# One-hots of the scatter sums made by ScalarE from a column of node numbers instead of by a TensorE product

## What was changed

The turned one-hot is no longer a product. The numbers `1 - relm`, which are `-rel` for an edge of the window and 1 for another, are turned once, at the end of the node phase, by three TensorE transposes into PSUM and one ScalarE instruction into a float32 column per item, `relc`. In the graph phase ScalarE squares `iota + relc` for each item (128 x 128, float32, from SBUF, the column as bias) into `M`, and one step later takes relu of one minus it over the three items at once (128 x 384, in place). The bank's relu now raises `evacuated` itself. `consumed`, which only the early gathers wait for, moves from the turned product to the last of the three products with `xr3`. The identity in bfloat16 and its copy by VectorE are gone, `zero` shrinks from 512 columns to 128, and `unit`, a column of ones, is set by VectorE.

```diff
+            act.wait_ge(rel_ps, 2)
+            nc.scalar.activation(relc[:, :], psI[:, 0:NI], ACT.Copy, bias=1.0, scale=-1.0).then_inc(xlr_sb, 1)
             act.wait_ge(c_in, 64)
+            act.wait_ge(xlr_sb, NW + 1)
...
             for i in range(NW // 2):
                 project(1, i)
+            pe.wait_ge(rel_set, 2)
+            for c in range(CH):
+                last = nc.tensor.transpose(psI[:, c * CI:(c + 1) * CI], relm[:, c, :], ident[0:CI, 0:CI])
+            last.then_inc(rel_ps, 1)
...
-            dve.wait_ge(consts, 5)
-            c(nc.vector.tensor_copy(identb[:, :], ident[:, :]))
...
-                turned = nc.tensor.matmul(psE[:, e, DX:DX + P], mt, identb[:, :], start=True, stop=True)
+                for j in range(3):
+                    last = nc.tensor.matmul(psE[:, e, 0:DX], mt, xr3[:, bass.ds(w * (3 * DX) + j * DX, DX)], start=(j == 0), stop=False)
                 if u == 1:
-                    turned.then_inc(consumed, 1)
-                for j in range(3):
-                    nc.tensor.matmul(psE[:, e, 0:DX], mt, xr3[:, bass.ds(w * (3 * DX) + j * DX, DX)], start=(j == 0), stop=False)
+                    last.then_inc(consumed, 1)
...
+                nc.scalar.activation(L[s % RL][:, u * DX:(u + 1) * DX], psE[:, e, 0:DX], ACT.Relu).then_inc(evacuated, 1)
+
+            def square(s, u):
+
+                i = s * U + u
                 if u == 0 and s >= RM:
                     act.wait_ge(agged, s - RM + 1)
                 if (s, u) == (RM - TS - LS, 0):
                     act.wait_ge(tab_out, 16 * (NB + 1))
-                nc.scalar.activation(L[s % RL][:, u * DX:(u + 1) * DX], psE[:, e, 0:DX], ACT.Relu)
-                nc.scalar.copy(M[:, s % RM, u * P:(u + 1) * P], psE[:, e, DX:DX + P]).then_inc(evacuated, 1)
+                nc.scalar.activation(M[:, s % RM, u * P:(u + 1) * P], iota32[:, :], ACT.Square, bias=relc[:, i:i + 1]).then_inc(placed, 1)
+
+            def place(s):
+
+                act.wait_ge(placed, (U + 1) * (s + 1) - 1)
+                nc.scalar.activation(M[:, s % RM, :], M[:, s % RM, :], ACT.Relu, bias=unit[:, 0:1], scale=-1.0).then_inc(placed, 1)
...
             def copy_alpha(b):
                 act.wait_ge(alpha_ps, b + 1)
+                act.wait_ge(placed, (U + 1) * GPB * (b + 1))
...
                     if s < STEPS and u < items(s):
                         evacuate(s, u)
+                    if u == 0 and 1 <= s <= STEPS:
+                        if s == 1:
+                            act.wait_ge(marked, 3)
+                        place(s - 1)
+                    if s < STEPS:
+                        square(s, u)
```

More of the change, by code:

```diff
@@ L196, in gnn_moe @@
             attb = gsb("attb", [P, DX])
-            identb = gsb("identb", [P, P], BF16)
             srcI = gsb("srcI", [P, NI], I32)
+            relc = gsb("relc", [P, NI])
             G = gsb("G", [P, RG, U * DX])
@@ L241, in node_phase @@
 def node_phase(nc, v):
[L243 to L246, removed]
+    (x, src, dst, Wl, Wr, att, bias, gamma, beta, srcp, dstp, xl_tab, rel_d, ends_d, ident, prow, iota32,
+     xs, xn, xr3, attb, bg, srcI, relc, wrow, wblk, G, M, gathered, relb, rel_in, valid, gd, ends_out, zslot, zset) = (v[k] for k in (
+         "x src dst Wl Wr att bias gamma beta srcp dstp xl_tab rel_d ends_d ident prow iota32 "
+         "xs xn xr3 attb bg srcI relc wrow wblk G M gathered relb rel_in valid gd ends_out zslot zset").split())
     with ExitStack() as ctx:
@@ L298, in node_phase @@
         psE = psT
-        x_in, w_in, c_in, pad_set, src_tab, dst_tab, last_in, src_in, dst_in, xl_out = map(sem, (
-            "x_in", "w_in", "c_in", "pad_set", "src_tab", "dst_tab", "last_in", "src_in", "dst_in", "xl_out"))
+        x_in, w_in, c_in, src_tab, dst_tab, last_in, src_in, dst_in, xl_out = map(sem, (
+            "x_in", "w_in", "c_in", "src_tab", "dst_tab", "last_in", "src_in", "dst_in", "xl_out"))
         consts, dv, rooted, normed, xT_ps, xT_sb, proj, xlr_sb, before_set, t_ps, t_set, rel_set, rel_ps = map(
@@ L349, in _ @@
                 act.dma_start(flat[0:E].rearrange("(a b) -> a b", a=16), a.rearrange("(a b) -> a b", a=16)).then_inc(done, 16)
-                act.wait_ge(pad_set, 2)
+                act.wait_ge(consts, 2)
                 act.dma_start(flat[E:E + EPAD].rearrange("(a b) -> a b", a=1), pad[0:1, i, :]).then_inc(done, 16)
@@ L378, in _ @@
                         nc.scalar.copy(xr3_part(i, 0), xlr[:, 2 * i:2 * i + 2, 1, :]).then_inc(xr_hi, 1)
+            act.wait_ge(rel_ps, 2)
+            nc.scalar.activation(relc[:, :], psI[:, 0:NI], ACT.Copy, bias=1.0, scale=-1.0).then_inc(xlr_sb, 1)
             act.wait_ge(c_in, 64)
+            act.wait_ge(xlr_sb, NW + 1)
         @block.gpsimd
         def _(g):
-            nc.gpsimd.memset(pad[:, 0, :], NPAD - 1).then_inc(pad_set, 1)
-            nc.gpsimd.memset(pad[:, 1, :], 0).then_inc(pad_set, 1)
+            nc.gpsimd.memset(pad[:, 0, :], NPAD - 1).then_inc(consts, 1)
+            nc.gpsimd.memset(pad[:, 1, :], 0).then_inc(consts, 1)
             nc.gpsimd.iota(iotai[:, :], pattern=[[1, NI]], base=0, channel_multiplier=0).then_inc(consts, 1)
@@ L389, in _ @@
             nc.gpsimd.memset(ident[:, :], 0.0).then_inc(consts, 1)
-            g.wait_ge(consts, 4)
+            g.wait_ge(consts, 6)
             nc.gpsimd.affine_select(out=ident[:, :], in_=ident[:, :], compare_op=ALU.not_equal, fill=1.0, base=0,
@@ L410, in _ @@
         def _(pe):
-            pe.wait_ge(consts, 5)
+            pe.wait_ge(consts, 7)
             pe.wait_ge(before_set, 1)
@@ L462, in _ @@
             nc.vector.memset(by_head(attb[:, :])[:, :, HD:HX], 1.0).then_inc(zeroed, 1)
-            dve.wait_ge(consts, 3)
+            dve.wait_ge(consts, 5)
             c(nc.vector.tensor_copy(iotak[:, :], iotai[:, :]))
@@ L534, in _ @@
             c.then(nc.vector.tensor_tensor(valid, clampd[:, :, :], dstF[:, :, :], ALU.is_equal))
-            c.then(nc.vector.scalar_tensor_tensor(out=relm[:, :, :], in0=dstF[:, :, :], scalar=1.0, in1=valid,
-                                                  op0=ALU.add, op1=ALU.mult))
+            nc.vector.scalar_tensor_tensor(out=relm[:, :, :], in0=dstF[:, :, :], scalar=1.0, in1=valid,
+                                           op0=ALU.add, op1=ALU.mult).then_inc(rel_set, 1)
+            dve.wait_ge(rel_set, 2)
             nc.vector.tensor_scalar(rel8[:, :, :], relm[:, :, :], -1.0, None, ALU.add).then_inc(rel8_set, 1)
@@ L553, in graph_phase @@
 def graph_phase(nc, v):
-    (xl_tab, rel_d, tab_d, ends_d, thr_d, ident, identb, prow, bg, xs, xn, xr3, attb, srcI, wrow, wblk, G, M, msg, gathered, relb, rel_in,
+    (xl_tab, rel_d, tab_d, ends_d, thr_d, ident, prow, bg, xs, xn, xr3, attb, srcI, wrow, wblk, G, M, msg, gathered, relb, rel_in, iota32, relc,
      marks, valid, gd, cut, ends_out, zslot, zset, zout, xs_d, agg) = (v[k] for k in (
-         "xl_tab rel_d tab_d ends_d thr_d ident identb prow bg xs xn xr3 attb srcI wrow wblk G M msg gathered relb rel_in "
+         "xl_tab rel_d tab_d ends_d thr_d ident prow bg xs xn xr3 attb srcI wrow wblk G M msg gathered relb rel_in iota32 relc "
          "marks valid gd cut ends_out zslot zset zout xs_d agg").split())
@@ L586, in graph_phase @@
         gcol = sb("gcol", [P, HEADS])
-        zero = sb("zero", [P, 512], BF16)
+        unit = sb("unit", [P, 1])
+        zero = sb("zero", [P, P], BF16)
         one = sb("one", [RB, P])
@@ L604, in graph_phase @@
         folded = sem("folded")
+        placed = sem("placed")
         block = ctx.enter_context(nc.Block())
@@ L760, in _ @@
                         for j in range(NW * D // 512):
-                            nc.tensor.matmul(agg[:, j * 512:(j + 1) * 512], zero[:, 0:P], zero[:, :], start=True, stop=False,
-                                             skip_group_check=True)
+                            nc.tensor.matmul(agg[:, j * 512:(j + 1) * 512], zero[:, :], zero[:, :].unsqueeze(1).broadcast_to([P, 512 // P, P]),
+                                             start=True, stop=False, skip_group_check=True)
                     if 0 <= b < NB:
@@ L1031, in _ @@
             c(V.memset(zero[:, :], 0.0))
+            c(V.memset(unit[:, :], 1.0))
             dve.wait_ge(dv, c.n)
```

## The program it belongs to

```
xl = (x @ W_l).reshape(N, HEADS, HEAD_DIM);  xr = (x @ W_r).reshape(N, HEADS, HEAD_DIM)
e = xl[src] + xr[dst];  e = where(e >= 0, e, 0.2 * e)
score = einsum('ehd,hd->eh', e, att)
alpha = softmax of score over the edges of one dst
agg = segment_sum(alpha[:, :, None] * xl[src], dst)
```

## Where the time went without the edit

| | us |
|---|---|
| median of 3 runs | 867.55 (864.24 to 868.76) |
| the profiled execution's own time | 871.44 |
| its span, first to last instruction | 869.7 |
| granted TensorE clock, mean over the span | 0.907 |
| TensorE matmul busy | 718.2 (83%) |
| VectorE busy | 570.1 (66%) |
| GpSimd busy | 414.7 (48%) |
| ScalarE busy | 355.1 (41%) |

### Its profile

One profiled execution on the slowest core, in us unless ns is written; L12 is line 12 of the kernel. 1 busy time (PEld: TensorE's weight loads), 2 busy tenths in 40 slices (PEclk: granted clock), 3 DMA queues, 4 the chain that ended last, 5 costly groups with the idle time before them and its releaser, 6 DMA issues. The chain is left out here.

```text
span 869.7 us, 14146 instructions
## 1 busy us (share of the span) xinstructions
PE 718.2 (83%) x4135; PEld 489.1 (56%) x4137; DVE 570.1 (66%) x1355; ACT 355.1 (41%) x1248; POOL 414.7 (48%) x403
## 2 busy tenths in 40 slices
PE   4833777898899979898989897987955499999995
PEld 2722445666666756676656575665634255555553
DVE  6652667787878867787768787778697343434333
ACT  1411334554555645564545464556533121121220
POOL 1566666277566766676656676500226011212111
PEclk9965899999999989998999998999855699999998
DMA  4545544143434343434334433282299899999995
GB/s 122 105 120 150 114 119 117 50 114 103 111 98 115 95 114 89 107 97 113 94 105 99 114 97 105 75 163 48 78 410 409 261 327 362 371 370 364 370 387 201
DMA packets 66650, 149.19 MB, mean 172 GB/s; under 512 B 17229, under 2 KB 34589, under 8 KB 66544
## 3 DMA queue, kind: packets, MB, share of 16 engines
q1 hardware_dynamic: 45696, 95.05, 33.3%
q0 software_dynamic: 18288, 50.79, 21.3%
q10 hardware_dynamic: 2592, 2.43, 1.0%
HBM read 133.18 MB, written 15.35 MB: 171 GB/s over the span
## 5 line engine op out<-in xcount | busy, mean ns | idle before, releaser
L144 POOL DMA_INDIRECT G<-xl_tab,srcI x322 | 347.7, 1080 | 189.3 <-issue 80.9
L795 ACT ACTIVATE L<-psE 128x264 f32<-128x264 f32 x322 | 125.6, 390 | 276.3 <-PE psE L706 190.0
L706 PE MATMUL psE<-G,ident 128*128 128x264 f32 x644 | 207.6, 406 | 0.0
L719 PE MATMUL agg<-msg,M 128*128 128x256 f32 x644 | 191.0, 396 | 8.1 <-issue 6.4
L703 PE MATMUL psE<-xr,MT 128*128 x966 | 174.4, 290 | 0.0
L866 DVE TENSOR_TENSOR L<-L,attb 128x792 f32<-128x792 f32 x108 | 105.4, 976 | 82.6 <-ACT M L796 53.4
L699 PE MATMUL psE<-identb,MT 128*128 128x128 bf16 x322 | 73.5, 228 | 80.9 <-issue 37.8
L719 PEld LDWEIGHTS agg<-msg,M 128*128 128x128 f32 x644 | 118.2, 195 | 34.9 <-issue 18.4
L817 ACT ACTIVATE msg<-G,A 128x64 f32<-128x64 f32 x428 | 135.3, 353 | 1.3 <-PE agg L719 1.0
L703 PEld LDWEIGHTS psE<-xr,MT 128*128 128x128 bf16 x966 | 87.3, 101 | 42.2 <-issue 6.1
L874 DVE TENSOR_REDUCE S<-L 128x12 f32<-128x792 f32 x108 | 105.6, 978 | 3.4
(11 more groups left out here) (302 smaller groups left out, 702.1 us busy)
## 6 DMA issues: line engine op xcount, KB each, us to landing
w<-in_L_ffn_W SPq DMA_DIRECT2D x120, 512.0 KB
relb<-rel_d SPq DMA_DIRECT2D x36, 144.0 KB
G<-xl_tab,srcI POOLq DMA_INDIRECT x322
tabs<-tab_d SPq DMA_DIRECT2D x48, 98.2 KB
xs_d<-zslot SPq DMA_DIRECT2D x4, 1032.0 KB, 14.6
X<-xs_d SPq DMA_DIRECT2D x58, 64.5 KB, 9.8
xn<-in_L_ffn_W SPq DMA_DIRECT2D x6, 512.0 KB
h_in<-in_L_ffn_W SPq DMA_DIRECT2D x6, 512.0 KB
```

Of the source, the lines that this page charges most:

```text
L144: nc.gpsimd.indirect_dma_start(out=G[:, g % RG, u * DX:(u + 1) * DX], out_offset=None, in_=xl_tab, in_offset=bass.IndirectOffsetOnAxis(ap= ...
L706: nc.tensor.matmul(psE[:, e, 0:DX], ident[:, :], G[:, s % RG, u * DX:(u + 1) * DX], start=False, stop=True).then_inc(expanded, 1)
L719: last = nc.tensor.matmul(agg[:, bass.ds(w * D, D)], M[:, s % RM, u * P:(u + 1) * P], msg[:, s % RA, u * D:(u + 1) * D], start=False, stop ...
L795: nc.scalar.activation(L[s % RL][:, u * DX:(u + 1) * DX], psE[:, e, 0:DX], ACT.Relu)
```

## Forecast, written ahead of the run

The prediction took TensorE, fullest member of a ring of waiting engines, as nearest its limit. Terms of -13, -4 and +3 gave -14 us, from the median of 867.55 to 853.5 us; the 8-in-10 range was 843 to 871.

## On the chip

The edit saved 1.4% of the run time.

| | before | after |
|---|---|---|
| median, us (runs) | 864.67 (19), 857.19 to 871.16 | 858.76 (19), 845.79 to 865.44 |
| ratio, 95% interval | | 0.9855 (0.9811 to 0.9899) |
| the profiled execution, its span | 871.44, 869.7 | 861.25, 859.3 |
| granted TensorE clock, mean | 0.907 | 0.906 |

A forecast was written before the change was run, and what follows sets the result against it.

The forecast's parts named there:

- The product's term: Graph phase, TensorE: dropping 322 turned products shortens its stream by 18 us at most; three quarters counted, 13 us gained.
- rival 1: Graph phase: the products were hidden anyway, behind GpSimd, VectorE and unnamed waits; 863 to 867 us, chance 20%.
- rival 3: Clock: less work between the same gaps lets TensorE's granted clock fall more often; about 867, up to 875 us, chance 7%.
- The bank's release: Graph phase: relu instead of the copy behind it frees each bank 0.15 us sooner; 4 us gained, between 0 and 13.
- ScalarE behind the squares: Graph phase, ScalarE's queue: exponentials and the copy of alpha stand behind longer instructions; 3 us lost, between 0 and 10.
- ScalarE's 104 us at nothing: Graph phase: squares and wide relus add 104 us of ScalarE work, all within its idle time, so 0 counted.
- Rival 2: Graph phase: ScalarE becomes the bound, its instructions overlapping less, and the kernel is slower; about 879 us, chance 13%.
- the ring: Graph phase: engines waiting on one another in a circle, with TensorE as the fullest member; 4.84 us per step.
- Rival 4: ScalarE's square isn't at hand: it and the exponential take turns with 24 table loads, 31 us; 884 us, chance 2%.
- The node phase: Before the graph phase: three transposes and one ScalarE instruction, under 1 us, hidden by 7 us of gathers.

The follow-up runs named there:

- the first experiment: Changed kernel with the turned product put back on TensorE, its result read by nobody; 1.002 (0.9971 to 1.007) of the kernel before.
- the later measurements: The unedited changed kernel measured twice more, on two different chips, against the kernel before on the same chip: 0.9948 and 0.9942.
- The late release: Changed kernel with TensorE and VectorE waiting for an item's square instead of its relu, so banks are released later; 1.006 (1.0017 to 1.0102) of the kernel before.
- the last measurement: The unedited changed kernel measured again on another chip; 0.9942 (0.9909 to 0.9975) of the kernel before.
- the second group: Follow-up runs measured on one chip beside the unedited changed kernel, which had 0.9948 (0.9917 to 0.9979) of the kernel before there.
- the third: Another group of follow-up runs, measured beside the unedited changed kernel, which had 0.9942 (0.9909 to 0.9975) of the kernel before there.

## Afterwards

### Why the prediction was right, and where it was not

**The product's term is the step that was mis-sized.** "I count three quarters, 13 us, because TensorE's stream paces most items" is not what the runs show. The bounds were right (18 at most, and items did come from 1.27 to 1.22 us apart), but only 13% of an added stream and a quarter of a removed one reach the end, and by the first experiment against the later measurements the product is worth 6.5 us. The whole change gave 5. So 2 to 7 us is the fair size of the term: 2.3 by the four products, 6.5 by the first experiment. The first ratio, for which 13 to 14 fit, hangs on 7 executions, and the medians of the same measurement give 5.9 us; that it came out beside the 14 of the forecast is luck and confirms nothing. A small thing beside it: the forecast lets the next product's weight load take the place of the one that goes. The rows show a load for every product (4137 beside 4135, 3818 beside 3818 after), so 319 loads went and none came in their place.

**The reason given against rival 1 was the wrong one.** "VectorE's and GpSimd's idle time ends at TensorE, not the other way round" was true of the rows and didn't carry the conclusion. GpSimd's idle time ended at TensorE's sums in the kernel before (66.7 us) and does so still, and yet taking a third of its gathers saves 72 us. What the rows had to set against it is occupancy with the gaps: in the stretch of 426 us after, 244 gathers x (1.106 + 0.30) = 343 us, 80% of it, beside a TensorE at 88%, while the step was longer than TensorE's own stream by 0.7 us before (4.84 against 4.1) and by 0.85 after (4.73 against the 3.88 of fewer gathers). That two members so full, tied by waits, leave neither one the pace alone is my reading and not shown by a run. The sign that the prediction named for rival 1 came: "items are 1.22 apart but a step still takes 4.8 us" (4.73). So rival 1's mechanism describes the kernel better than the forecast's, with this correction: the product was mostly, not wholly, hidden, and the clock has a part in it (rival 3 below). Its time of 863 to 867 was for nothing gained from the product; 5 us under the kernel before, as two of the measurements have it, is 862.5.

**The bank's release.** -4 was taken for 0.15 us. The late release puts some 3 us on each 0.15, so the size agrees. It rests on proportion and on a comparison across chips.

**ScalarE behind the squares.** +3 was taken, because exponentials stand behind longer work. VectorE's wait for them was 33.2 us in the profile before (30.0 in the stretch of the earlier trace rows), 11.1 in the one after and 30.9 in that of the last measurement: it varies by more than the term, and no sign of a loss is in it. The first experiment bounds release and this term together: +0.2%, -2.5 to +6 us, where the sum -4 + 3 was -1.

**ScalarE's 104 us at nothing** held. The work took 84 us more of busy time; without it nothing is gained, and another half of the squares costs nothing. Rival 2's mechanism is real only further out (the halved and separate kernel, +7.5 us). The rule of the Trainium skill's "ScalarE: Activation LUTs", Rules for kernel authors, that relu belongs on VectorE, would have put the work on an engine that is also hidden here. Leaving out VectorE's weighing changes nothing, so these runs show no price for either place, but no run put the squares and relus on VectorE. The advantage per element that this rule gives as its reason is for bf16, and this work is float32.

**Rival 3, the clock, is in part borne out.** One profile of each kernel hides it: the mean granted clock is 0.906 as against 0.907, and between the sixth slice and the twenty-ninth six slices have an 8 where four had one. The mean over all executions on one chip shows it: 0.911 against 0.916 before beside the second group, 0.914 against 0.920 beside the third. On the chip of the second group the order is that of TensorE's work: 0.895 with two parts of `xr`, 0.911 changed, 0.916 before, 0.937 with four products. If TensorE paced all the time, 0.005 to 0.006 of 865 us would be 4 to 5 us, so as an upper estimate the clock took back as much as the change gave. No run holds the clock fixed, so how much of the missing 8 us is the clock's and how much was hidden behind the ring stays open, and whether the clock fell because the product was gone or because of waits too.

**The others.** Rival 4: there is one table load at the exponentials' line, of 1283 ns, as before; the square was at hand. The node phase: the first relu of the graph phase starts at 56.9 us in the profile after, and the last at 575.7, where the last of the kernel before starts at 585.2: 9.5 of the 10.2 us by which the two profiled executions differ arise between them, none ahead.

**What stays open** is why the gathers hold TensorE back. The experiment removes two things at once, GpSimd's work of describing 81 gathers and their transfers (11 MB of 51; the DMA share of the stretch goes from 0.39 to 0.36). No row shows TensorE waiting for a gather to land: at 400 us the kernel after has recorded 225 gathers and the products that add the rows of 211 items, 14 items fewer, and line 713 has 0.0 us of idle time in front of it. Nor do I know what happens in the unnamed waits. Fewer gathers are not the only way to be rid of them: with four products and every gather in place, ScalarE's unnamed idle time before the relu is 1.5 us from 200 to 480 us, at most 1.1 at a time, where the kernel after has 18.7, and yet the step was no shorter. Telling the two apart would need gathers of the same number with fewer bytes, or transfers issued from another queue; it wasn't tried.

### What to carry to other kernels

That an engine's idle time ends at the fullest engine doesn't make the fullest engine the pace of the ring. Compare the step with that engine's own stream: here 4.84 us against 4.1, and the missing part was worth more than any product. Before costing a removal by its stream, add the same work several times over: four products more showed that an item's stream reaches the end at 13%, with the clock's answer in that figure, so compare the granted clock over all executions too. And a run that thins the work of each neighbour in turn finds the one that counts.

### What the runs showed of the hardware

- ScalarE started a relu 5.6 and 5.7 us after the end that the profile models for the products that fill its bank (307.39 to 313.03 after, 304.69 to 310.42 in the earlier trace rows), and the profile names nothing for most of it. In the stretch of 200 to 480 us the longest idle time before that relu is 1.3 us with a third of the gathers left out, and the longest unnamed one 1.1 us with four products more and all gathers.
- 966 more products than before the change (four unread ones in place of one per item) cost 0.5% against the kernel before (1.0% against the changed kernel on the same chip), while the granted clock of the stretch was 1.00, its upper level of 2.4 GHz, where the kernel after has 0.95:

```profile
200.00:480.00 280.00, 263.16 (x1972) 207.50 (x1972) 215.70 (x412) 191.85 (x635) 182.48 (x170) 1.00 0.38 102
```

- ScalarE's time for a square of 128 x 128 from SBUF is 393 ns and for 64 columns of it 342 (648 of them in the kernel of halved squares and separate relus), so a half costs nearly as much as the whole:

```profile
L808 ACT ACTIVATE M<-iota,relc 128x64 f32<-128x64 f32 x648 | 188.2, 342 | 0.0
```
